# A recurrent attention kernel: reordering the opening, splitting the packed weights, and moving sums onto TensorE

**Profiler page.** How to read it: one execution, slowest core, us unless ns; L and a number is a source line. 1 busy time by engine, 2 the same in 40 slices (tenths; PEclk the granted TensorE clock), 3 DMA queues, 4 the chain that set the end, 5 groups by cost and what they waited for, 6 DMA issues and landing times.

```text
span 121.7 us, 2933 instructions; the slowest of 8 cores (121.0 to 121.7 us)
## 1 busy us (share of the span) xinstructions
PE 107.8 (89%) x1080; PEld 62.1 (51%) x1080; DVE 61.7 (51%) x211; ACT 63.3 (52%) x140; POOL 42.9 (35%) x72
## 2 busy tenths in 40 slices
PE   6999999978978999999999899998999996989251
PEld 2334354434545467576564565665555784563140
DVE  0605691064553254633224638566434753689963
ACT  4102276487353558777555767557423645642720
POOL 8221920639722224224212232354323350112740
PEclk9999999999999999999999999999999999985955
DMA  3999974878988778888765799889770000000001
GB/s 119 218 308 254 286 298 159 245 227 232 315 264 267 192 228 227 279 256 250 213 196 185 222 239 322 220 267 298 224 199 25 5 0 0 3 0 5 0 0 43
DMA packets 12497, 22.19 MB, mean 182 GB/s; under 512 B 1217, under 2 KB 3777, under 8 KB 12354
## 3 DMA queue, kind: packets, MB, share of 16 engines
q1 hardware_dynamic: 12194, 21.55, 60.0%
q10 hardware_dynamic: 288, 0.44, 1.3%
HBM read 12.42 MB, written 9.57 MB: 181 GB/s over the span
## 4 chain that ended last, share of the span: by engine, by line
PE 74%; DVE 14%; issue 5%; ACT 5%; POOL 1%; DVEq 0%; ACTq 0%
PE ps L1057 16%; PE ps L1076 11%; PE ps L1090 7%; PE ps L1034 7%; PE ps L934 6%; PE ps L990 6%; PE ps L962 3%; PE ps L1004 3%; DVE s_sb L719 2%; PE ps L997 2%; ACT raw_sb L483 2%; PE ps L972 2%; PE ps L978 2%; DVE attn L912 1%; PE ps L1130 1%
## 5 line engine op out<-in xcount | busy, mean ns | idle before, releaser
L719 DVE CUSTOM_DVE_ANT_0 s_sb<-ps,bd 128x512 f32<-128x512 f32 x32 | 22.1, 690 | 34.8 <-PE ps L1057 34.8
L387 POOL TENSOR_SCALAR s_sb<-s_sb,s_max 128x512 f32<-128x512 f32 x32 | 22.3, 698 | 45.8 <-DVE s_max L719 45.8
L483 ACT ACTIVATE raw_sb<-ps 128x576 f32<-128x576 f32 x32 | 20.8, 651 | 18.3 <-PE ps L1034 17.4
L1057 PE MATMUL ps<-keys,qu 32*128 32x256 f32 x128 | 23.0, 423 | 4.2 <-DVE s_max L719 1.8
L1034 PE MATMUL ps<-rp,qv 32*128 32x288 f32 x128 | 24.3, 453 | 0.2 <-ACT raw_sb L483 0.2
L489 ACT ACTIVATE prob<-ps 128x512 f32<-128x512 f32 x32 | 18.9, 594 | 7.1 <-PE ps L1076 7.1
L1076 PE MATMUL ps<-wa,s_sb 128*128 128x128 f32 x128 | 20.7, 286 | 0.0
L1076 PEld LDWEIGHTS ps<-wa,s_sb 128*128 128x128 f32 x128 | 13.5, 140 | 11.1 <-issue 6.3
L1057 PEld LDWEIGHTS ps<-keys,qu 32*128 32x128 f32 x128 | 10.3, 183 | 12.4 <-issue 5.7
L1034 PEld LDWEIGHTS ps<-rp,qv 32*128 32x128 f32 x128 | 9.8, 183 | 2.7 <-issue 2.1
L1090 PE MATMUL ps<-prob,v_ext 128*32 128x128 f32 x256 | 8.6, 276 | 0.8 <-ACT prob L489 0.8
(11 more groups left out here) (136 smaller groups left out, 142.6 us busy)
## 6 DMA issues: line engine op xcount, KB each, us to landing
windows<-raw_sb SPq DMA_DIRECT2D x32, 288.0 KB, 3.7
bd<-windows SPq DMA_DIRECT2D x32, 256.0 KB, 4.8
wb<-pack_b SPq DMA_DIRECT2D x1, 1316.0 KB, 11.5
x<-x_all SPq DMA_DIRECT2D x4, 256.0 KB, 7.0
wi<-w_int SPq DMA_DIRECT2D x1, 576.0 KB, 11.5
wa<-pack_a SPq DMA_DIRECT2D x1, 392.0 KB, 5.7
wave<-waves ACTq DMA_DIRECT2D x1, 288.0 KB, 3.3
xo<-x_own SPq DMA_DIRECT2D x1, 192.0 KB, 3.1
```

The source lines that it names most:

```text
L387: pool.tensor_scalar(s_sb[:, u % S_RING, :], s_sb[:, u % S_RING, :], -1.0, s_max[:, u % (2 * S_RING):u % (2 * S_RING) + 1], ALU.mult, ALU. ...
L483: act.activation(raw_room(u).rearrange("p (a n) -> p a n", a=2), RAW, ACT.Copy).then_inc(S["raw_out"], 1)
L719: dve.tensor_tensor_reduce(s_sb[:, u % S_RING, :].rearrange("p (f n) -> p f n", f=HALVES), SCORE, bd_room(u).rearrange("p (f n) -> p f n", ...
L1057: ins = pe.matmul(SCORE[:, half, :], qu[at, slot, pair, t * P:(t + 1) * P], keys0[at, t, slot, :], start=True, stop=True)
```

**Old kernel.**

- time, median of 3 runs: 123.76 us (123.66 to 123.77)
- the profiled execution's own time: 123.61 us
- span of its slowest core, from the first to the last instruction: 121.7 us
- granted TensorE clock, mean: 0.961
- PE busy: 107.8 us (89%)
- DVE, ACT, POOL busy: 61.7, 63.3, 42.9 us
- moved by DMA: 22.19 MB, mean 182 GB/s

**Task.**

```python
x = L0_attn_w                                   # 4 x 512 x 128
xn = layernorm(x)
q, k, v = (xn @ W.T for W in (Wq, Wk, Wv))      # 16 heads of 8
AC = (q + u_bias) @ k^T                          # per head, 512 x 512
BD = rel_shift((q + v_bias) @ (sin_rpe @ Wr.T)^T)
s = softmax((AC + BD) / sqrt(8)) @ v
g = silu(ffn(xn))                                # silu-gated, integer weights, hidden 384
x = x + s * g
xn = layernorm(x)
s = attention over the 4 batch entries of one position, 16 heads of 8, then @ Wproj.T + bproj
g = silu(moe(xn))                                # router softmax, top 2 of 8 experts, Wi[e] @ Wo[e]
out = x + s * g
```

**Change tried.**

- The 22 opening matmuls on zeros become 12, and all other `fill` matmuls go. The projections and the raw blocks ahead of the loop stand in another order, and use other PSUM banks.
- The first packed weights are split in two transfers: `wa` (position weights, identity, small columns) and `ww` (query, key and value weights).
- The inverse deviations are made on GpSimd by a power of -0.5, in place of a square root on ScalarE and a reciprocal on VectorE. ScalarE loads the table of Exp at the start.
- Keys are made one slot of four heads at a time instead of two, and the extras of the loop stand one to a step. Statistics and normalization of batches 2 and 3, and the weight casts, go into loop steps.
- The products of the experts with tile 0, and their gating, go from behind the loop into steps 29 and 30; the expert weight products into steps 25 and 27, from 29 and 31. The last group of values does its first three heads before the fourth exponential.
- At the end, the softmax of the second layer is scaled before it weighs the values, one view of four is weighed on GpSimd, and TensorE sums the views (in place of VectorE and of the transpose) and the experts of tile 1 (in place of GpSimd).

```diff
...
-WARM_UP = 22
-WR, WQ, WK, WV, IDENT, UB = 0, 2 * D, 3 * D, 4 * D, 5 * D, 6 * D
+WARM_UP = 12
...
+        def weigh(eng, m):
+            t, other = divmod(m, PER_TILE)
+            v = (kv_other[:, t, D:2 * D] if other else qkvr[:, t, 2 * D:3 * D]).rearrange("p (h d) -> p h d", h=H)
+            return eng.tensor_tensor(pv1[:, :, m, :].rearrange("p t (h d) -> p t h d", h=H),
+                                     sc[:, :, m, :].unsqueeze(3).to_broadcast([P, TILES, H, DH]),
+                                     v.unsqueeze(1).to_broadcast([P, TILES, H, DH]), ALU.mult)
...
+            sp.dma_start(ww[:, :], pack_w).then_inc(in_ww, 16)
...
+            def own_inverse():
+                pool.wait_ge(S["own_aggr"], TILES + 1)
+                done(pool.tensor_tensor(rstd_o[:, :], mv_o[:, :, 1], eps_col[:, :].to_broadcast([P, TILES + 1]), ALU.add))
+                pool.tensor_tensor(rstd_o[:, :], rstd_o[:, :], minus_half[:, :].to_broadcast([P, TILES + 1]), ALU.pow).then_inc(S["own_rstd"], 1)
+            def inverse(b):
+                pool.wait_ge(S["x_aggr"], CHUNKS * (b + 1))
+                t = slice(CHUNKS * b, CHUNKS * (b + 1))
+                done(pool.tensor_tensor(rstd[:, t], mv[:, t, 1], eps_col[:, :].to_broadcast([P, CHUNKS]), ALU.add))
+                pool.tensor_tensor(rstd[:, t], rstd[:, t], minus_half[:, :].to_broadcast([P, CHUNKS]), ALU.pow).then_inc(S["x_rstd"], 1)
             def normed(b):
-                pool.wait_ge(S["x_rstd"], b + 1)
                 t = slice(CHUNKS * b, CHUNKS * (b + 1))
                 done(pool.tensor_tensor(xn[:, t, :], x[:, t, :], mv[:, t, 0:1].to_broadcast([P, CHUNKS, D]), ALU.subtract))
+                pool.wait_ge(S["x_rstd"], b + 1)
                 pool.tensor_tensor(xn[:, t, :], xn[:, t, :], rstd[:, t].unsqueeze(2).to_broadcast([P, CHUNKS, D]), ALU.mult)\
                     .then_inc(xn_ready[b], CHUNKS)
...
             one_columns(0)
+            own_inverse()
             space_weights(0, WQ)
             space_weights(1, WK)
             double_queries()
+            inverse(0)
             normed(0)
+            inverse(1)
             clear_values(1)
             one_columns(1)
-            normed(2)
-            normed(3)
-            casts()
...
+            pool.wait_ge(S["other_out"], 1)
+            pool.wait_ge(S["scaled1"], 1)
+            weigh(pool, VIEW_POOL).then_inc(S["weighed_pool"], 1)
...
-            act.activation(table_try[:, :], eps_col[:, :], ACT.Sqrt)
-            act.wait_ge(S["own_aggr"], TILES + 1)
-            act.activation(rstd_o[:, :], mv_o[:, :, 1], ACT.Sqrt, bias=eps_col[:, 0:1]).then_inc(S["own_sd"], 1)
+            act.activation(table_try[:, :], eps_col[:, :], ACT.Exp)
...
             raw_out(0)
-            deviations(1)
+            normed(1)
+            xT_out(0)
             raw_out(1)
-            normed(1)
+            xT_out(1)
             raw_out(2)
-            xT_out(0)
-            raw_out(3)
-            xT_out(1)
-            raw_out(4)
-            deviations(2)
-            raw_out(5)
             k_out(0, 0)
-            deviations(3)
+            for u in range(3, AHEAD):
+                raw_out(u)
             act.activation(ffn_tokens[0], own_turned, ACT.Copy).then_inc(S["x_high"], 1)
-            raw_out(6)
-            act.activation(table_try[:, :], eps_col[:, :], ACT.Exp)
...
-            for half in range(E_CNT // E_HALF):
-                gate_experts(0, half)
+                if u - 1 in STEP_EXPERTS:
+                    gate_experts(0, STEP_EXPERTS.index(u - 1))
...
             rp_out(0)
+            rp_out(1)
             spreads(0)
-            inverse(0)
             qv_out(0)
             spreads(1)
-            inverse(1)
+            qv_out(1)
+            rp_out(2)
             dve.wait_ge(S["x_rstd"], 2)
             dve.scalar_tensor_tensor(out=x_offset[:, :], in0=mv[:, CHUNKS:2 * CHUNKS, 0], scalar=-1.0, in1=rstd[:, CHUNKS:2 * CHUNKS],
                                      op0=ALU.mult, op1=ALU.mult).then_inc(S["x_offset"], 1)
-            rp_out(1)
-            qv_out(1)
-            spreads(2)
-            spreads(3)
-            inverse(2)
+            qv_out(2)
             qu_out(0)
-            rp_out(2)
-            qv_out(2)
-            inverse(3)
...
+            expert_sum(0)
             select(GROUPS - 1)
             layer0_spread(last, layer0_out(last, layer0_shares(last)))
             normed1(last)
-            expert_sum(0)
...
-            peak = mark(dve.tensor_reduce(top[:, :, :], by_view, AX.X, ALU.max))
-            added = router_choose(last, ranked)
-            after(peak)
-            dve.tensor_tensor(sc[:, :, :, :], sc[:, :, :, :], top[:, :, :].unsqueeze(2).to_broadcast([P, TILES, VIEWS, H]),
+            over_views = [P, TILES, VIEWS, H]
+            link(dve.tensor_reduce(top[:, :, :], by_view, AX.X, ALU.max))
+            dve.tensor_tensor(sc[:, :, :, :], sc[:, :, :, :], top[:, :, :].unsqueeze(2).to_broadcast(over_views),
                               ALU.subtract).then_inc(S["shifted1"], 1)
-            router_gate(last, added)
+            router_gate(last, router_choose(last, router_rank(last)))
             dve.wait_ge(S["exped1"], 1)
+            link(dve.tensor_reduce(total[:, :, :], by_view, AX.X, ALU.add))
+            link(dve.reciprocal(total[:, :, :], total[:, :, :]))
+            dve.tensor_tensor(sc[:, :, :, :], sc[:, :, :, :], total[:, :, :].unsqueeze(2).to_broadcast(over_views),
+                              ALU.mult).then_inc(S["scaled1"], 1)
             dve.wait_ge(S["other_out"], TILES)
-            for m in range(VIEWS):
-                v = vals(*divmod(m, PER_TILE)).rearrange("p (h d) -> p h d", h=H)
-                ins = dve.tensor_tensor(pv1[:, :, m, :].rearrange("p t (h d) -> p t h d", h=H),
-                                  sc[:, :, m, :].unsqueeze(3).to_broadcast([P, TILES, H, DH]),
-                                  v.unsqueeze(1).to_broadcast([P, TILES, H, DH]), ALU.mult)
-                ready = mark(ins)
-            dve.wait_ge(S["total1"], 1)
-            inverse = mark(dve.reciprocal(total[:, :, :], total[:, :, :]))
-            after(ready)
-            for t in range(TILES):
-                ready = mark(dve.tensor_reduce(attn[:, t, :], pv1[:, t, :, :].rearrange("p m c -> p c m"), AX.X, ALU.add))
-            after(inverse)
-            after(ready)
-            for t in range(TILES):
-                shares = attn[:, t, :].rearrange("p (h d) -> p h d", h=H)
-                dve.tensor_tensor(shares, shares, total[:, t, :].unsqueeze(2).to_broadcast([P, H, DH]), ALU.mult).then_inc(S["attn_done"], 1)
+            dve.wait_ge(S["scaled1"], 1)
+            for m in VIEWS_DVE:
+                weigh(dve, m).then_inc(S["weighed"], 1)
...
             make_rp(0)
-            fill(4, WARM)
+            make_rp(1)
             pe.wait_ge(S["own_xn"], TILES + 1)
             for t in range(TILES + 1):
                 ins = pe.transpose(B(OWN_TURN)[:, t * P:(t + 1) * P], xno[:, t, :], ident)
             ins.then_inc(S["own_turned"], 1)
-            fill(2, WARM)
+            make_rp(2)
             pe.wait_ge(S["own_evac"], 2)
             make_qv(0)
-            make_rp(1)
-            fill(3, WARM)
+            make_qv(1)
...
-                pe.wait_ge(S["exped"], GROUP * (i + 1))
+                early = GROUP - 1 if i == GROUPS - 1 else GROUP
+                pe.wait_ge(S["exped"], GROUP * i + early)
                 if i >= 1:
                     pe.wait_ge(S["selected"], i)
                 if h == 0:
                     pe.wait_ge(S["v_out"], PER_TILE * (t + 1))
                     pe.wait_ge(S["ones_set"], PER_TILE * (t + 1) + 1)
-                for c in range(CHUNKS):
-                    for j in range(GROUP):
-                        ins = pe.matmul(B(OUT)[j * OW:(j + 1) * OW, 0:P], v_ext[:, t, c, h + j, :], prob_t(GROUP * i + j)[:, c, :],
-                                        start=(c == 0), stop=(c == CHUNKS - 1))
+                for heads in (range(early), range(early, GROUP)):
+                    if len(heads) == 0:
+                        break
+                    if heads.start:
+                        pe.wait_ge(S["exped"], GROUP * (i + 1))
+                    for c in range(CHUNKS):
+                        for j in heads:
+                            ins = pe.matmul(B(OUT)[j * OW:(j + 1) * OW, 0:P], v_ext[:, t, c, h + j, :], prob_t(GROUP * i + j)[:, c, :],
+                                            start=(c == 0), stop=(c == CHUNKS - 1))
                 ins.then_inc(S["pv_done"], 1)
...
             raw(0)
-            make_qv(1)
+            turn_x(0)
             raw(1)
-            fill(4, WARM)
-            turn_x(0)
+            pe.wait_ge(S["rp_out"], 3)
+            make_qv(2)
+            turn_x(1)
             raw(2)
-            fill(2, WARM)
-            turn_x(1)
-            raw(3)
-            pe.wait_ge(S["xT_out"], 1)
-            make_rp(2)
-            raw(4)
```

(193 more changed lines are left out.)

55 lines of the change are left out of this document (15 added, 40 removed).

**After the run.** Run time went up by 4.8%.

The kernel after takes 130.39 us (129.0 to 130.88) against 123.76 before: slower, by a ratio of 1.0477 (1.0388 to 1.0566). The ratios in this document rest on fast executions alone, those in which no die ran over 1% longer than the other at a lower clock (two of four here, 130.28 and 129.0 us, and two of six in the run with 22 opening zeros), while the medians are of all. The prediction was 120.2 us. In the profiled execution (130.28 us) the eight spans differ, 123.4 to 128.4 us, where before they lay within 0.7 us of each other; the mean granted clock is 0.880 to 0.945 by core, and the longest span is that of the core with the lowest clock.

A forecast was written before the change was run, and what follows sets the result against it. The prediction took TensorE to bound the kernel, with ScalarE setting the pace in the opening. Its terms, 4.1 - 1.9 + 0.3 + 0.8 + 0.2 = 3.5 us off, gave 120.2 us, range 117.6 to 122.8.

The forecast's parts named there:

- 7.54 us of opening zeros: Ahead of the loop: matmuls on zeros on TensorE, behind which the first raw block starts at 13.49 us.
- Its way to the slow side: Whole kernel: earlier start waited away in the loop, added costs stay, about 125.0 us; chance of slower 0.07.
- window transfers: In the loop: it already runs at the pace of these transfers, so the earlier start is waited away.
- slow sums: In the slower outcome: sums that still cost 1.2 us, beside 1.9 us for the experts.
- First scores 5 us earlier: Ahead of the loop: first scores at about 24 us instead of 28.87; 4.1 us of the gain stay.
- The first raw block: Ahead of the loop: made near 9.5 us instead of starting at 13.49, with the weights split.
- Experts of tile 0 in the loop: In the loop: their products cost TensorE 1.88 us; VectorE's mostly hidden sum gives 0.3 us back.
- Splitting the last values: At the end of the loop: takes about 0.8 of their 1.08 us off the path.
- The end even: Behind the loop: VectorE's lost reductions against TensorE's wait, sums and eight view products; even, perhaps 0.2 us better.
- the prediction's better case: At the end: a fuller TensorE may keep the clock up, so the eight view products take 2.2 us.
- its worse: At the end: eight view products at the low-clock pace take 3.8 us, ending at 119 against 117.84 before.

**Why the prediction was wrong.**

The main cause of the slowdown is TensorE's clock in the opening. The change took away the matmuls on zeros that stood in TensorE's waits, and in the new order the first transposes wait for GpSimd; between 12 and 14 us TensorE then works 0.85 of 2 us, and the granted clock goes to 0.50, that is from 2.4 to 1.2 GHz, until after 36 us on the slowest core. A raw block takes 1.33 us there instead of 0.76. Every core was at half clock for a part of the opening, three of them only past 22 us, in waits for ScalarE's copies of the raw blocks. With zeros put back in the waits and four more at the start, and nothing else changed, the clock stayed at 1.00 on every core until 100 us and the time fell from 130.39 to 125.1 us: 5.3 of the 6.6 us lost (4.5 of 5.9 us with the executions of 130.28 and 129.0 us alone). With only the ten opening matmuls put back it stayed at 130.46 us. The Trainium skill, "TensorE: Matmul & The Clock Gate", section "HAM oscillation — how this bites in real kernels", has batches of matmuls with waits for DMA between them start again at the low clock. The trace of the kernel after shows the same behind a wait for GpSimd: 0.44 of 2 us busy on core 0 between 12 and 14 us, and a mean clock of 0.61 in the next 2 us.

Point by point:

- **The zeros were counted as a cost alone.** The prediction counted 7.54 us of opening zeros as something in front of the first block, and looked at the clock for the tail alone. It had no rival in which TensorE slows down in the opening. Its way to the slow side was window transfers, experts and slow sums, put at 125.0 us, and the range ended at 122.8. (Its own terms give more: 1.9 and 1.2 us on 123.76 are 126.9, or 125.8 with its gains of 0.3 and 0.8; even so it would have come nearer to 130.39 by luck, since the cause was not in it.) What losing the zeros does to the clock was a term put at nothing, and it was worth 5.3 us: this is the step that failed most.
- **First scores 5 us earlier, from 28.87 to 24.** It failed twice. The chain's entry at 28.87 us in the profile before is that of the second block; the first starts at 26.66 on that core, and the table load starts at 26.58 us, beside it and not ahead of it. And even at full clock the new opening gives 25.9 to 27.4 us, where the kernel before has 25.8 to 26.7. The first raw block does start earlier, at 11.0 instead of 13.4 us (9.5 was predicted), but the copy of the second stands in ScalarE's order behind the normalization of batch 1, and that waits for GpSimd, which makes the inverse deviation of batch 1 only after it has normalized batch 0. ScalarE's timeline in the kernel after:

```profile
11.79 0.65 ACT L492 ACTIVATE raw_sb<-ps 128x576 f32<-128x576 f32 x1 [2.88 <-PE ps L1004]
14.57 1.65 ACT L475 ACTIVATE xn<-x,x_offset,rstd 128x128 f32<-128x128 f32 x4 [2.13 <-DVE x_offset L696]
16.13 0.58 ACT L456 ACTIVATE xnT<-ps 128x512 f32<-128x512 f32 x1
16.61 0.63 ACT L492 ACTIVATE raw_sb<-ps 128x576 f32<-128x576 f32 x1
```

  The second copy starts 4.8 us after the first; later ones follow each other by 1.5 us at full clock. The prediction named this order and still priced it as a gain of 5 us. With the raw copies ahead of the normalization (and zeros, and the experts behind the loop) the kernel took 122.73 us instead of 124.03, and its first scores started 1.1 to 2.5 us earlier.
- **Experts of tile 0 in the loop, 1.9 us lost and 0.3 won back.** Roughly right in size. With them behind the loop again the loop, from first scores to the end of the last values, took 75.4 instead of 77.3 us on the slowest cores, and the time fell by 1.1 us, since some came back in the tail. Their gating also stands in ScalarE's order ahead of the last two exponentials; how much of the loss is ScalarE's and how much TensorE's was not separated.
- **Splitting the last values, 0.8 us won.** It brought some 0.1 us; no run takes it out alone. In the kernel before, the values end 1.9 us after the last transposes (100.98 to 102.85); in the kernel after 2.1 us (107.35 to 109.45), because the last two exponentials follow the gating back to back; with the experts behind the loop 1.7 us. The wait only moved: the group, started before its last exponential is done, takes 1.55 or 1.82 us instead of 1.08.
- **The end even.** This held, at 17.0 us against 16.9 from the last values to VectorE's last instruction. TensorE's eight products that sum the views took 1.95 us at full clock, near the 2.2 of the prediction's better case and not the 3.8 of its worse.

The rest of the account is small: at full clock and with the experts in their old place the kernel takes 124.03 us, the same as before (123.91 in the same session), so all else in the change, together and with the zeros that it needs, brought nothing that could be measured.

**What to carry to other kernels.**

Before taking out work that looks idle on TensorE, read the granted clock beside the busy time of every stretch and ask what each wait will look like without it: here one pause of 1.4 us halved the clock on the slowest core, and the pauses together cost 5 us. Take the dates of the first steps of a loop from the timeline and not from the chain, which may enter at a later step. When work is started earlier, follow the in-order queue of the engine that takes its result over, since a copy behind a wait gives the whole gain back.

**What the runs showed of the hardware.**

- The eight cores of one launch fell to half clock at different times in the same program, at 8 us on core 1 and only past 22 us on cores 2, 5 and 7; the spans spread over 5.0 us, and the slowest core sets the time.
- Pauses differ in what they do: the kernel before without its later zeros had TensorE busy 3.0 of 4 us from 16 to 20 us and kept the full clock in the recorded execution, while the kernel after with 22 opening zeros, busy 2.62 of 4 us from 12 to 16 with one long pause, did not on its slowest core. Four further executions of the first had cores with mean clocks of 0.81 to 0.94, so its full clock cannot be counted on.
- Where the clock falls in the tail matters too. With the experts behind the loop, the two cores whose clock was full from 105 to 110 us fell behind it, under the sum of tile 1's experts, and needed 17.9 to 18.0 us from the last values to VectorE's last instruction; the six others needed 16.5 to 17.0.
- On GpSimd the power of -0.5 is dear for its size: 1.01 us for 128x4, 0.88 for 128x3 and 0.56 for 128x1, where the addition ahead of it takes 0.20 us for 128x4. The square root on ScalarE and the reciprocal on VectorE that it replaced took 0.30 and 0.18 us.
